# ProductKeys' last output in three column pieces, and the head of Lightning in its last slots

## The chip, the cores and the metric

One Trainium2 chip, eight NeuronCores. One program runs on all eight; cores 0 to 3 compute the first of two sequences, cores 4 to 7 the second, and each core at the end writes its quarter of the sequence. The cores exchange nothing. The metric is the device time in microseconds of the slowest core. A core has a matrix engine (TensorE, PE in the profile), VectorE (DVE), ScalarE (ACT), GpSimd (POOL) and SyncE (SP, which here issues the transfers); each works through its own list of instructions in order, and they wait for each other by semaphores.

## The reference

Eight layers on a tensor of 2 x 1024 tokens x 128, each followed by a residual sum and a normalisation over the 128 columns (mean and variance, `eps` 1e-5). The change touches the end of the second layer (product keys, a mixture of tiny experts) and the beginning of the third (lightning attention):

```
# layer 2, product keys: 8 heads, 32 x 32 = 1024 experts, the best 8 of each head
h = einsum('bnd,bnhkd->bnhk', x, down_embed[indices]);  h = softmax(scores) * gelu_tanh(h)
out = einsum('bnhk,bnhkd->bnd', h, up_embed[indices])
x = layernorm(x + out)
# layer 3, lightning attention: 16 heads, 4 key/value heads of 64, chunks of 128 tokens
q = rope(x @ Wq.T);  k = rope(x @ Wk.T);  v = x @ Wv.T
per chunk: o = ((q k^T) * decay mask) v + (q * q_dec) state
           state = blk_dec * state + (k * k_dec)^T v
x = layernorm(x + o @ Wo.T)
```

## The kernel before, in words

Each core has 1024 tokens in 8 tiles of 128; four tiles are a group of 512. Activations lie twice in memory: `x` with tokens on partitions, `xT` turned.

**ProductKeys** computes all 1024 experts for all tokens (`gelu`, in place), and then a weight for each expert and token. A loop does this in 64 slots, `i = 8 t + h`, for tile `t` and head `h`. In a slot, TensorE makes the ranks of head `i + 2` (two matmuls of 512 columns, L715, called a rank below), and adds the weights of head `i` to a sum over heads (eight transposes, L649, a sum). Between them VectorE turns ranks into weights (L937), from products that GpSimd makes up to six slots ahead (L1030; two of them, slots 58 and 61, VectorE makes itself). A rank waits for the weights of two slots before, a sum for those of its own slot. After head 7 of a tile, VectorE multiplies the sum into `gelu` (L951, the gate), and the first sum of the next tile waits for that gate, as it uses the same banks. Once per tile, at head 4, TensorE builds the next tile's rank table (64 small matmuls, L635, a turn), which ScalarE copies (L802). In slots with `h` 2 and 7 of all tiles but the last, TensorE multiplies constants to keep its clock up (L164, dummies).

When a group's four tiles are gated, eight matmuls of 512 columns over `gelu` give its output (`out_pe`, L674, bank 3). Those of group 0 stand in slots 36 to 43, one in each. Those of group 1 stand behind the loop, all eight, and wait for the gate of tile 7.

**Lightning** starts with group 0's values (four matmuls of 256 columns, L1112, copied by ScalarE at L1217). Then there are ten projections, two of keys and eight of queries, each of them two matmuls of 512 columns (L1122 and L1123: as it is, and with its halves swapped), in two pairs of banks used in turn. VectorE rotates each (L1247, L1250), GpSimd adds the halves (L1306). A projection waits until the one two before it is rotated. Between the projections the norm of ProductKeys' group 1 is done: the residual sum (VectorE, L209), a transpose back (TensorE, L172), statistics (VectorE, L222 to L227), a power (GpSimd, L243), normalisation (VectorE, L235), a transpose forth (TensorE, L182) and a copy (ScalarE, L189). `STATS`, `APPLY`, `FORTH` and `TURN` of the class say at which projection each stands. GpSimd clears the attention's state (L1299) when ProductKeys' output is complete, before its first addition, and SP then loads the next layer's weights.

The order of all this is written out by hand, as the loops show; there is no scheduler.

Of the kernel before, what the change touches and what calls it, by code (L numbers as in the profile page):

```python
# [11 lines left out]
ACT = mybir.ActivationFunctionType  # L12
# [6 lines left out]
P = 128  # L19
# [3 lines left out]
GT = 4  # L23
GW = GT * P
# [401 lines left out]
class ProductKeys:  # L426
# [23 lines left out]
    PAUSES = {2: 8, 7: 4}  # L450
    OWN = (58, 61)
    OUT, Y, BACK, STATS, APPLY, FORTH = 8 * GT + 4, 8 * GT + 14, 8 * GT + 15, 8 * GT + 16, 8 * GT + 17, 8 * GT + 18

# [60 lines left out]
    def pe(self, pe):  # L514
# [150 lines left out]
    def out_pe(self, pe, g, first, count):  # L665

        net = self.net
        if first == 0:
            pe.wait_ge(net["p_gw"], GT * (g + 1))
            pe.wait_ge(net["p_sim_copied"], NT)  # L670
            if g:
                pe.wait_ge(net["xT_done"], NG + g)
        for c in range(first, first + count):
# [389 lines left out]
class Lightning:  # L1063
# [9 lines left out]
    ORDER = (8, 9, 0, 1, 2, 3, 4, 5, 6, 7)  # L1073
    STATS, APPLY, FORTH, TURN = 1, 3, 6, 8

# [25 lines left out]
    def pe(self, pe):  # L1101

        net, bank = self.net, self.net.bank
        xT = net.xT[0]
        pe.wait_ge(net["w2_loaded"], 16 * 12)
        for g in range(NG):
            n = LN[2] + g
            net.group_start(pe, 2, g)
            xg = xT[:, g * GW:(g + 1) * GW]
            for k in range(GT):  # L1110
                t = g * GT + k
                mm = pe.matmul(net.pairs[3][:, k * 2 * P:(k + 1) * 2 * P], xT[:, t * P:(t + 1) * P], self.wv,  # L1112
                               start=True, stop=True)
            mm.then_inc(net["l_v"], 1)
            for p, c in enumerate(self.ORDER):
                i = 10 * g + p
                w, wr = (self.wq[:, c, :], self.wqr[:, c, :]) if c < 8 else (self.wk[:, c - 8, :], self.wkr[:, c - 8, :])
                if i >= 2:
                    pe.wait_ge(net["l_rotated"], i - 1)
                if p == 1:  # L1120
                    pe.wait_ge(net["l_vk_copied"], 2 * g + 1)
                pe.matmul(bank[4 + 2 * (p % 2)], w, xg, start=True, stop=True)  # L1122
                pe.matmul(bank[5 + 2 * (p % 2)], wr, xg, start=True, stop=True).then_inc(net["l_qk"], 1)  # L1123
                if p == 0:
# [5 lines left out]
            pe.wait_ge(net["l_vk_copied"], 2 * (g + 1))  # L1130
            for k in range(GT):
# [27 lines left out]
            mm.then_inc(net["out_ready"], 1)  # L1159

    def turn_keys(self, pe, g):
# [46 lines left out]
    def act(self, act, ch):  # L1208

        net = self.net  # L1210
        net.layer_start(act, 2)
        for g in range(NG):
            act.wait_ge(net["out_ready"], LN[2] + g)
            if g:
                act.wait_ge(net["l_vd"], GT * g - GT * g // 8)
            act.wait_ge(net["l_v"], g + 1)
            act.activation(self.v.rearrange("p a b -> p (a b)"), net.pairs[3][:, :], ACT.Copy) \  # L1217
               .then_inc(net["l_vk_copied"], 1)
            net.norm_act(act, LN[2] + g - 1)
# [11 lines left out]
    def dve(self, dve, ch):  # L1231
# [3 lines left out]
        for g in range(NG):  # L1235
            pos = (g % 2) * GW
            net.norm_dve_y(dve, LN[2] + g - 1, bank=None if g else 3)
            for p, c in enumerate(self.ORDER):
                if p == self.STATS:
                    net.norm_dve_stats(dve, ch, LN[2] + g - 1)  # L1240
                if p == self.APPLY:
                    net.norm_dve_apply(dve, LN[2] + g - 1)
# [51 lines left out]
    def pool(self, pool, ch):  # L1294
# [5 lines left out]
        for g in range(NG):  # L1300
            for p, c in enumerate(self.ORDER):
                if p == 1:
                    net.norm_pool(pool, LN[2] + g - 1)
# [18 lines left out]
    def decayed_values(self, pool, t):  # L1322

        net = self.net
        pool.wait_ge(net["l_vk_copied"], 2 * (t // GT) + 1)
        if t >= 2:
# [1499 lines left out]
def build(nc, io, out):  # L2826

    with ExitStack() as ctx:
        net = Net(nc, ctx)
        layers = [make(net) for make in LAYERS]  # L2830
        query, keys, light, gelu, forget, silu, linear, tasks = layers
        net.keys, net.linear, net.forget = keys, linear, forget
        block = ctx.enter_context(nc.Block())
# [220 lines left out]
```

## Time and profile before

| | us |
|---|---|
| median of 3 runs | 912.48 (909.42 to 931.15) |
| profiled execution | 911.01 |
| its span, on its slowest core (core 4) | 909.2 |
| its spans on all cores | 902.1 to 909.2 |
| TensorE busy | 807.0 (89%) |
| VectorE busy | 566.4 (62%) |
| ScalarE busy | 323.5 (36%) |
| GpSimd busy | 295.6 (33%) |

The span runs from the first to the last instruction of a core; the profiled execution's time is 1.8 us longer. TensorE's busy share includes the passage of a matmul through the array, so overlapping records count as one; a record's listed length is longer than the time until the next one starts. An fp32 matmul is two records.

### The profile page before, as it was taken

What the parts mean: (1) busy time and instruction counts of PE and PEld (TensorE: products, weight loads), DVE (VectorE), ACT (ScalarE), POOL (GpSimd) and SP (SyncE); (2) the same over time, 40 slices, a digit from 0 to 9 for tenths busy, and PEclk for the clock granted to TensorE, in tenths of its full rate; (3) what the DMA queues carried; (4) which work ended last, traced back from release to release, by engine and by line L of the source; (5) the groups of instructions that cost most, each with busy time, mean ns of one, the idle gap of its engine ahead of it and who ended that gap; (6) DMA issues with size and microseconds to landing.
All of it is one profiled execution on the core that took longest, in us unless ns stands there. A gap on an engine that the chain in (4) does not pass through costs nothing.

```text
span 909.2 us, 11658 instructions; the slowest of 8 cores (902.1 to 909.2 us)
## 1 busy us (share of the span) xinstructions
PE 807.0 (89%) x4024; PEld 414.8 (46%) x4052; DVE 566.4 (62%) x1706; ACT 323.5 (36%) x668; POOL 295.6 (33%) x231
## 2 busy tenths in 40 slices
PE   6889888888978989889999998887899989999876
PEld 3456456665755434344433333343343344444343
DVE  1776789999986664752342356567888433632566
ACT  2344524443320111013243362353455653323222
POOL 0002367777763771841000500201000013434320
PEclk9999999999999999999999999989999979999988
DMA  8200600000000600003000042143012000000200
GB/s 231 81 1 17 187 1 1 1 1 2 1 1 1 199 0 1 0 1 120 1 0 1 4 82 28 24 75 60 1 56 104 1 1 1 0 1 0 92 1 6
DMA packets 16628, 31.56 MB, mean 35 GB/s; under 512 B 4926, under 2 KB 13486, under 8 KB 15150
## 3 DMA queue, kind: packets, MB, share of 16 engines
q1 hardware_dynamic: 15802, 30.72, 12.4%
q8 instruction: 32, 0.52, 0.2%
q14 instruction: 26, 0.21, 0.1%
q0 software_dynamic: 768, 0.10, 0.1%
HBM read 28.91 MB, written 1.70 MB: 34 GB/s over the span
## 4 chain that ended last, share of the span: by engine, by line
PE 61%; DVE 22%; issue 8%; POOL 4%; ACT 3%; DMA 1%; POOLq 0%; SPq 0%; DVEq 0%; ACTq 0%
PE banks L1511 7%; PE banks L1526 5%; DVE work L937 4%; PE banks L2310 4%; DVE late_weights L2151 3%; PE banks L2311 3%; PE banks L1947 3%; PE banks L2354 3%; PE banks L1925 3%; PE banks L1906 3%; PE banks L649 2%; PE banks L635 2%; PE banks L1158 2%; PE banks L674 2%; PE banks L1122 2%
## 5 line engine op out<-in xcount | busy, mean ns | idle before, releaser
L1030 POOL TENSOR_TENSOR work<-work 128x1024 f32<-128x1024 f32 x62 | 120.1, 1968 | 53.6 <-DVE work L1008 40.2
L2151 DVE TENSOR_REDUCE late_weights<-banks 128x1 f32<-128x512 f32 (+3 forms) x192 | 94.9, 550 | 17.4 <-PE banks L1908 14.2
L1973 ACT ACTIVATE work<-banks 128x1024 f32<-128x1024 f32 (+3 forms) x96 | 73.6, 809 | 60.6 <-PE banks L1927 45.7
L937 DVE SCALAR_TENSOR_TENSOR work<-banks,work 128x1024 f32<-128x1024 f32 x64 | 76.5, 1213 | 14.6 <-PE banks L715 7.6
L1577 ACT ACTIVATE work<-banks,expert_weights 128x512 f32<-128x512 f32 x68 | 46.2, 686 | 91.7 <-PE banks L1511 91.7
L243 POOL TENSOR_TENSOR rstd<-variance_eps,constants 128x4 f32<-128x4 f32 (+1 forms) x17 | 16.9, 995 | 181.5 <-DVE variance_eps L227 181.4
L1511 PE MATMUL banks<-xT,expert_weights 128*128 128x512 f32 x136 | 74.3, 630 | 1.3 <-ACT work L1577 1.3
L2275 POOL DMA_DIRECT2D work<-late_weights x24 | 12.6, 531 | 180.3 <-DVE late_weights L2148 140.0
L649 PE MATMUL banks<-constants,work 128*128 128x128 f32 x512 | 68.2, 278 | 3.2 <-DVE expert_weights L951 3.1
L649 PEld LDWEIGHTS banks<-constants,work 128*128 128x128 f32 x512 | 60.6, 144 | 17.7 <-issue 7.8
L1906 PE MATMUL banks<-work 96*128 96x512 bf16 (+3 forms) x192 | 58.1, 340 | 6.5 <-DVE late_weights L2176 3.2
L2448 POOL TENSOR_TENSOR work<-work 128x512 f32<-128x512 f32 x32 | 40.5, 1265 | 68.1 <-PE banks L2354 42.6
L1605 DVE TENSOR_TENSOR x_tokens<-work,banks 128x512 f32<-128x512 f32 x40 | 27.4, 686 | 54.5 <-ACT work L1577 54.5
L2417 DVE TENSOR_TENSOR work<-work,banks 128x512 f32<-128x512 f32 x36 | 24.7, 687 | 54.5 <-PE banks L2311 50.8
L715 PE MATMUL banks<-work 128*128 128x512 bf16 x112 | 35.3, 387 | 25.1 <-DVE work L937 23.8
L1925 PE MATMUL banks<-work 128*128 128x512 bf16 (+3 forms) x180 | 46.6, 327 | 3.1 <-DMA work<-late_weights 1.9
L2398 ACT ACTIVATE work<-banks 128x512 f32<-128x512 f32 x36 | 21.5, 597 | 65.1 <-PE banks L2310 65.0
L1947 PE MATMUL banks<-work 128*32 128x512 f32 (+3 forms) x384 | 41.8, 508 | 0.0
L1526 PE MATMUL banks<-x_tokens,expert_weights 128*128 128x512 f32 x80 | 41.2, 598 | 0.0
L2310 PE MATMUL banks<-xT,expert_weights 128*128 128x512 f32 x72 | 40.2, 642 | 0.0
L1906 PEld LDWEIGHTS banks<-work 96*128 96x128 bf16 x192 | 18.5, 100 | 45.4 <-DVE late_weights L2151 26.0
L2311 PE MATMUL banks<-xT,expert_weights 128*128 128x512 f32 x72 | 37.7, 605 | 0.0
(346 smaller groups left out, 1552.0 us busy)
## 6 DMA issues: line engine op xcount, KB each, us to landing
expert_weights<-in_e_w SPq DMA_DIRECT2D x2, 2176.0 KB
late_weights<-in_t_tw SPq DMA_DIRECT2D x1, 2048.0 KB, 9.8
work<-split_q SPq DMA_DIRECT2D x32, 64.0 KB
expert_weights<-in_t_tw SPq DMA_DIRECT2D x1, 2048.0 KB, 7.6
work<-split_k SPq DMA_DIRECT2D x8, 192.0 KB
expert_weights<-in_e_wg SPq DMA_DIRECT2D x1, 1152.0 KB, 7.7
expert_weights<-in_e_wu SPq DMA_DIRECT2D x1, 1152.0 KB, 11.7
expert_weights<-in_e_wd SPq DMA_DIRECT2D x1, 1152.0 KB, 11.7
```

Of the source, the lines that this page charges most:

```text
L649: mm = pe.matmul(net.pairs[3][:, c * P:(c + 1) * P], self.wgt[:, i % self.RING, c * P:(c + 1) * P], net.ident, start=(h == 0 and c % 4 == ...
L937: dve.scalar_tensor_tensor(out=weights, in0=net.pairs[(2, 0)[h % 2]][:, :], scalar=8.0, in1=weights, op0=ALU.is_gt, op1=ALU.mult).then_inc ...
L1030: return engine.tensor_tensor(out=e, in0=bc(fx[:, h, :], 2, PKEYS), in1=bc(ed[:, PH + h, :], 1, PKEYS), op=ALU.mult)
L1511: pe.matmul(bank[4 + i % 2], self.w1[:, c, :], xT[:, g * GW:(g + 1) * GW], start=True, stop=True) \
L1526: pe.matmul(bank[g % 2], self.w2[:, d, :], src, start=(d == 0), stop=False) \
L1906: mm = pe.matmul(bank[:, 0:hi], q, k[:, 0:hi], start=True, stop=True)
L1925: mm = pe.matmul(bank[:, lo:GW], kt, self.qs[r][0:self.ROWS, g, h, lo:GW], start=True, stop=True)
L1947: mm = pe.matmul(net.bank[self.PV_BANK][32 * q:32 * q + 32, lo:GW], self.v[:, at:at + 32], self.e[:, n % 2, q, lo:GW], start=(j == 0), sto ...
L1973: act.activation(self.e[:, n % 2, 2 * pair:2 * pair + 2, lo:GW], net.pairs[2 + pair][:, :].rearrange("p (q t) -> p q t", q=2)[:, :, lo:GW] ...
L2151: dve.reduce_max(self.m[:, r, 2 * it + half, h:h + 1], bank[:, 0:width], AX.X).then_inc(net["f_unit_read"], 1)
L2310: pe.matmul(bank[4 + 2 * (i % 2)], self.wg[:, c, :], xg, start=True, stop=True).then_inc(net["e2_gate"], 1)
L2311: pe.matmul(bank[5 + 2 * (i % 2)], self.wu[:, c, :], xg, start=True, stop=True).then_inc(net["e2_up"], 1)
```

## The change

ProductKeys' output of group 1 is made in three column pieces by a new function, `ahead_pe`: tiles 4 and 5 (256 columns) in slots 53 to 56 and tile 6 (128 columns) in slots 57 to 60, two matmuls in each of these slots; tile 7 (128 columns) behind the loop. Lightning's values of group 0 are made in slots 59 and 61, into bank 2 instead of banks 6 and 7, and copied in two parts. The two matmuls of Lightning's projection 0 are put round the last sum. In Lightning's group 0 the residual sum, the transpose back, the statistics and the normalisation stand one projection later, as their places are counted from a projection that is now early. Group 1 keeps its order. ScalarE's wait for the layer's output before the first copy of values is gone.

```diff
+    AHEAD = ((GT, 2, (53, 54, 55, 56)), (GT + 2, 1, (57, 58, 59, 60)))
+    VALUES = (59, 61)
...
+                for first, tiles, slots in self.AHEAD:
+                    if i in slots:
+                        for c in (2 * slots.index(i), 2 * slots.index(i) + 1):
+                            self.ahead_pe(pe, first, tiles, c)
+                if i in self.VALUES:
+                    net.light.values_pe(pe, 0, self.VALUES.index(i), net.bank[2])
+                if i + 2 == NT * PH:
+                    net.light.project_pe(pe, 0, 0, 0)
...
-        self.out_pe(pe, NG - 1, 0, 8)
+        net.light.project_pe(pe, 0, 0, 1)
+        for c in range(8):
+            self.ahead_pe(pe, NT - 1, 1, c)
+
+    def ahead_pe(self, pe, first, tiles, c):
+
+        net = self.net
+        if c == 0:
+            pe.wait_ge(net["p_gw"], first + tiles)
+            pe.wait_ge(net["p_sim_copied"], NT)
+            pe.wait_ge(net["xT_done"], NG + NG - 1)
+        at = (first - GT) * P
+        mm = pe.matmul(net.bank[3][:, at:at + tiles * P], self.up[:, c, :],
+                       self.gelu[:, c, first * P:(first + tiles) * P], start=(c == 0), stop=(c == 7),
+                       skip_group_check=True)
+        if first + tiles == NT and c == 7:
+            mm.then_inc(net["out_ready"], 1)
...
-    STATS, APPLY, FORTH, TURN = 1, 3, 6, 8
+    COPIED = (2, 4)
+    BACK, STATS, APPLY, FORTH, TURN = (1, 0), (2, 1), (4, 3), 6, 8
...
+            for p in range(len(self.ORDER)):
+                for turned in range(2):
+                    if g or p:
+                        self.project_pe(pe, g, p, turned)
+                if p == self.BACK[g]:
                     net.norm_pe_back(pe, n - 1)
...
+    def values_pe(self, pe, g, part, bank):
...
+        if g == 0:
+            pe.wait_ge(net["w2_loaded"], 16 * 12)
+            pe.wait_ge(net["p_nqT_copied"], NT)
+            if part:
+                pe.wait_ge(net["l_vk_copied"], 1)
+        for k in range(2):
+            t = g * GT + 2 * part + k
+            mm = pe.matmul(bank[:, k * 2 * P:(k + 1) * 2 * P], xT[:, t * P:(t + 1) * P], self.wv,
+                           start=True, stop=True)
+        mm.then_inc(net["l_v"], 1)
+
+    def project_pe(self, pe, g, p, turned):
...
+        if i >= 2:
+            pe.wait_ge(net["l_rotated"], i - 1)
+        if i == 0:
+            pe.wait_ge(net["p_weights"], NT * PH - 1)
+        if i == 1:
+            pe.wait_ge(net["p_gw"], NT)
+        if p == 1:
+            pe.wait_ge(net["l_vk_copied"], self.COPIED[g])
+        pe.matmul(net.bank[4 + 2 * (p % 2)], w, xg, start=True, stop=True)
...
-            net.norm_dve_y(dve, LN[2] + g - 1, bank=None if g else 3)
             for p, c in enumerate(self.ORDER):
+                if p == self.BACK[g]:
+                    net.norm_dve_y(dve, LN[2] + g - 1, bank=None if g else 3)
```

TensorE, in slots 52 to 54 of ProductKeys' loop, from the turn of tile 7 on. Before (L715 is a rank, L649 a sum):

```order
L635 MATMUL banks23<-work 64x128 x64
L715 MATMUL banks01<-work 128x512 x2
L649 MATMUL banks67<-constants,work 128x128 x8
L715 MATMUL banks45<-work 128x512 x2
L649 MATMUL banks67<-constants,work 128x128 x8
```

The same place in the change (the turn is now L661, the rank L739, the sum L675, a piece of the output L622):

```order
L661 MATMUL banks23<-work 64x128 x64
L739 MATMUL banks01<-work 128x512 x2
L675 MATMUL banks67<-constants,work 128x128 x8
L622 MATMUL banks23<-expert_weights,late_weights 128x256 x2
L739 MATMUL banks45<-work 128x512 x2
L675 MATMUL banks67<-constants,work 128x128 x8
```

Behind each sum of slots 53 to 56 now stand two matmuls of 256 columns, ahead of the next slot's rank.

TensorE, from slot 61 to Lightning's projection 1. Before (the sums of slots 61 to 63 in one row, then the output, the values and projection 0):

```order
L715 MATMUL banks01<-work 128x512 x2
L649 MATMUL banks67<-constants,work 128x128 x24
L674 MATMUL banks23<-expert_weights,late_weights 128x512 x8
L1112 MATMUL banks67<-late_weights,xT0 128x256 x4
L1122 MATMUL banks45<-xT0,late_weights 128x512
L1123 MATMUL banks45<-xT0,late_weights 128x512
L172 MATMUL banks23<-constants,yT 128x128 x4
L1122 MATMUL banks67<-xT0,late_weights 128x512
```

The same place in the change (values L1189, projection L1209 and L1199):

```order
L739 MATMUL banks01<-work 128x512 x2
L675 MATMUL banks67<-constants,work 128x128 x8
L1189 MATMUL banks23<-late_weights,xT0 128x256 x2
L675 MATMUL banks67<-constants,work 128x128 x8
L1209 MATMUL banks45<-xT0,late_weights 128x512
L675 MATMUL banks67<-constants,work 128x128 x8
L1199 MATMUL banks45<-xT0,late_weights 128x512
L622 MATMUL banks23<-expert_weights,late_weights 128x128 x8
L1209 MATMUL banks67<-xT0,late_weights 128x512
L1199 MATMUL banks67<-xT0,late_weights 128x512
L172 MATMUL banks23<-constants,yT 128x128 x4
```

Of the output, only tile 7 is left behind the last sum; the values' second half and projection 0 stand ahead of it, and the transpose back has moved behind projection 1.

VectorE, from the last gate to the statistics, with what each row waits for. Before:

```order
L951 TENSOR_TENSOR expert_weights<-banks,expert_weights 128x8x128 [waits p_gelu,p_summed]
L209 SCALAR_TENSOR_TENSOR yT<-banks,xT 128x512 [waits out_ready,w2_loaded]
L1247 TENSOR_TENSOR work<-banks,late_weights 128x512 [waits l_qk]
L1250 TENSOR_TENSOR work<-banks,late_weights 128x512
L222 BN_STATS stats<-banks 128x6 [waits y_tokens]
```

In the change (the gate is L975, a rotation L1302 and L1305):

```order
L975 TENSOR_TENSOR expert_weights<-banks,expert_weights 128x8x128 [waits p_gelu,p_summed]
L1302 TENSOR_TENSOR work<-banks,late_weights 128x512 [waits l_qk,w2_loaded]
L1305 TENSOR_TENSOR work<-banks,late_weights 128x512
L209 SCALAR_TENSOR_TENSOR yT<-banks,xT 128x512 [waits out_ready]
L1302 TENSOR_TENSOR work<-banks,late_weights 128x512 [waits l_qk]
L1305 TENSOR_TENSOR work<-banks,late_weights 128x512
L222 BN_STATS stats<-banks 128x6 [waits y_tokens]
```

The rotation of projection 0 now stands ahead of the residual sum, and that of projection 1 ahead of the statistics.

## Rows read from the trace of the kernel before

**Rows 1.** The page, chain that ended last: share of the span by engine.
```profile
PE 61%; DVE 22%; issue 8%; POOL 4%; ACT 3%; DMA 1%; POOLq 0%; SPq 0%; DVEq 0%; ACTq 0%
```

**Rows 2.** Windows: length, busy of PE, PEld, DVE, ACT, POOL; clock; DMA share, GB/s.
```profile
270.30:287.35 17.05, 14.91 (x109) 11.69 (x110) 14.20 (x12) 0.60 (x1) 10.33 (x5) 1.00 0.00 1
287.35:288.65 1.30, 0.00 (x0) 0.00 (x0) 1.23 (x1) 0.00 (x0) 0.00 (x0) 1.00 0.00 0
...
299.24:308.94 9.70, 9.55 (x25) 4.07 (x24) 8.85 (x23) 0.00 (x0) 6.71 (x6) 1.00 1.01 312
```

**Rows 3.** Chain of waits, last gate to projection 6: start, length, what.
```profile
287.37 1.24 DVE expert_weights L951
288.65 7.13 PE banks L674 x16
295.79 1.73 PE banks L1112 x8
...
299.27 0.69 DVE work L1247
...
308.94 0.86 PE banks L1122 x2
```

**Rows 4.** Chain of waits, slots 37 and 38, and a later dummy group.
```profile
225.22 0.43 PE banks L715 x2
225.65 0.87 PE banks L649 x8
226.53 0.86 PE banks L674 x2
...
229.55 0.86 PE banks L164 x4
```

**Rows 5.** One line's records: min/median/max ns, first and last start.
```profile
L547 PEld LDWEIGHTS banks<-work,late_weights x32: 186/192/192, 77.0 to 80.4; 128*128 128x128 f32 x32
L547 PE MATMUL banks<-work,late_weights x32: 275/275/377, 77.0 to 80.5; 128*128 128x128 f32 x32
```

**Rows 6.** Timeline: start, length, engine, what [idle before it, and who ended that].
```profile
260.84 0.60 ACT L189 ACTIVATE xT<-banks 128x512 f32<-128x512 f32 x1 [1.27 <-PE banks L182]
...
279.40 0.38 PE L715 MATMUL banks<-work 128*128 128x512 bf16 x1 [1.14 <-DVE work L937]
...
281.30 1.37 DVE L1030 TENSOR_TENSOR work<-work 128x1024 f32<-128x1024 f32 x1
...
282.70 3.49 DVE L937 SCALAR_TENSOR_TENSOR work<-banks,work 128x1024 f32<-128x1024 f32 x3
...
297.63 1.02 ACT L1217 ACTIVATE work<-banks 128x1024 f32<-128x1024 f32 x1 [26.68 <-PE banks L1112]
```

**Rows 7.** Chain of waits, statistics and rotation in Lightning's head.
```profile
300.56 0.81 DVE stats L222 x4
...
301.97 0.59 DVE work L1247
302.56 0.61 DVE work L1250
```

**Rows 8.** Timeline, Lightning's head: clearing the state, the power, the normalisation.
```profile
295.91 1.81 POOL L1299 MEMSET work<- 128x2048 f32 x1 [14.33 <-PE banks L674]
...
302.05 1.02 POOL L243 TENSOR_TENSOR rstd<-variance_eps,constants 128x4 f32<-128x4 f32 x1 [0.15 <-DVE variance_eps L227]
...
304.35 1.36 DVE L235 TENSOR_SCALAR x_tokens<-banks,moments,rstd 128x128 f32<-128x128 f32 x4
```

**Rows 9.** Groups by line, 262 to 320 us: busy, mean ns; idle before.
```profile
L1306 POOL TENSOR_TENSOR work<-work 128x512 f32<-128x512 f32 x10 | 12.6, 1271 | 6.1 <-DVE work L1250 6.0
```

**Rows 10.** Cores: span and mean granted clock.
```profile
core 4: 909.2 us, clock 0.974
core 5: 902.1 us, clock 0.982
```

**Rows 11.** Windows, one low stretch of core 4 (columns as in rows 2).
```profile
739.38:750.75 11.38, 10.69 (x26) 5.57 (x25) 5.92 (x45) 4.59 (x6) 2.25 (x3) 0.56 0.00 1
```

More of the change, by code:

```diff
@@ L670, in out_pe @@
             pe.wait_ge(net["p_sim_copied"], NT)
-            if g:
-                pe.wait_ge(net["xT_done"], NG + g)
         for c in range(first, first + count):
@@ L1104, in pe @@
         xT = net.xT[0]
-        pe.wait_ge(net["w2_loaded"], 16 * 12)
         for g in range(NG):
             n = LN[2] + g
[L1108 to L1124, printed above, removed]
+            if g:
+                for part in range(2):
+                    self.values_pe(pe, g, part, bank[6 + part])
+            for p in range(len(self.ORDER)):
[3 more added lines that the diff above has]
+                if p == self.BACK[g]:
                     net.norm_pe_back(pe, n - 1)
@@ L1129, in pe @@
                     self.turn_keys(pe, g)
-            pe.wait_ge(net["l_vk_copied"], 2 * (g + 1))
+            pe.wait_ge(net["l_vk_copied"], self.COPIED[g] + 1)
             for k in range(GT):
@@ L1159, in pe @@
             mm.then_inc(net["out_ready"], 1)
+    def values_pe(self, pe, g, part, bank):
+        net = self.net
+        xT = net.xT[0]
+        if part == 0:
+            net.group_start(pe, 2, g)
+        if g == 0:
[9 more added lines that the diff above has]
+    def project_pe(self, pe, g, p, turned):
+        net = self.net
+        xg, c, i = net.xT[0][:, g * GW:(g + 1) * GW], self.ORDER[p], 10 * g + p
+        w, wr = (self.wq[:, c, :], self.wqr[:, c, :]) if c < 8 else (self.wk[:, c - 8, :], self.wkr[:, c - 8, :])
+        if turned:
+            pe.matmul(net.bank[5 + 2 * (p % 2)], wr, xg, start=True, stop=True).then_inc(net["l_qk"], 1)
+            return
+        if i >= 2:
[7 more added lines that the diff above has]
+        pe.matmul(net.bank[4 + 2 * (p % 2)], w, xg, start=True, stop=True)
     def turn_keys(self, pe, g):
@@ L1210, in act @@
         net = self.net
-        net.layer_start(act, 2)
         for g in range(NG):
-            act.wait_ge(net["out_ready"], LN[2] + g)
             if g:
+                act.wait_ge(net["out_ready"], LN[2] + g)
                 act.wait_ge(net["l_vd"], GT * g - GT * g // 8)
-            act.wait_ge(net["l_v"], g + 1)
-            act.activation(self.v.rearrange("p a b -> p (a b)"), net.pairs[3][:, :], ACT.Copy) \
-               .then_inc(net["l_vk_copied"], 1)
+                act.wait_ge(net["l_v"], 4)
+                act.activation(self.v.rearrange("p a b -> p (a b)"), net.pairs[3][:, :], ACT.Copy) \
+                   .then_inc(net["l_vk_copied"], 1)
+            else:
+                for part in range(2):
+                    act.wait_ge(net["l_v"], part + 1)
+                    act.activation(self.v[:, 2 * part:2 * part + 2, :].rearrange("p a b -> p (a b)"), net.bank[2], ACT.Copy) \
+                       .then_inc(net["l_vk_copied"], 1)
             net.norm_act(act, LN[2] + g - 1)
@@ L1236, in dve @@
             pos = (g % 2) * GW
-            net.norm_dve_y(dve, LN[2] + g - 1, bank=None if g else 3)
             for p, c in enumerate(self.ORDER):
-                if p == self.STATS:
+                if p == self.BACK[g]:
+                    net.norm_dve_y(dve, LN[2] + g - 1, bank=None if g else 3)
+                if p == self.STATS[g]:
                     net.norm_dve_stats(dve, ch, LN[2] + g - 1)
-                if p == self.APPLY:
+                if p == self.APPLY[g]:
                     net.norm_dve_apply(dve, LN[2] + g - 1)
@@ L1301, in pool @@
             for p, c in enumerate(self.ORDER):
-                if p == 1:
+                if p == self.STATS[g]:
                     net.norm_pool(pool, LN[2] + g - 1)
@@ L1324, in decayed_values @@
         net = self.net
-        pool.wait_ge(net["l_vk_copied"], 2 * (t // GT) + 1)
+        pool.wait_ge(net["l_vk_copied"], self.COPIED[t // GT])
         if t >= 2:
@@ L2831, in build @@
         query, keys, light, gelu, forget, silu, linear, tasks = layers
-        net.keys, net.linear, net.forget = keys, linear, forget
+        net.keys, net.light, net.linear, net.forget = keys, light, linear, forget
         block = ctx.enter_context(nc.Block())
```

## The prediction

> **What bounds the kernel now.** I read the chain of waits first, then its stretch from the last turn of ProductKeys to the last projection of Lightning's first group, then the windows, and the timeline of single instructions for prices. The chain is TensorE's for 61% of the span [rows 1], so what counts is how long TensorE is held in the stretch that the change touches.
>
> That stretch has two halves. In the loop, from the end of the last turn (270.30) to the end of the last sum (287.35), TensorE is shown busy for 14.91 of 17.05 us and VectorE for 14.20 [rows 2]: the two take turns at being late, and neither is full. A rank that waits 1.14 us for VectorE's weights is such a place [rows 6]. From the last gate on, almost everything is a single file [rows 3]: the gate takes 1.24 us on VectorE with TensorE empty; then the eight output matmuls of 512 columns take 7.13, with VectorE, ScalarE and GpSimd idle; then the values 1.73 and the first projection another 1.72; and only at 299.27 does VectorE rotate the first projection. From there to 308.94 (projection 6) VectorE is the bound, busy 8.85 of 9.70 us [rows 2]; behind that TensorE is. The granted clock is 1.00, the 2.4 GHz level, throughout [rows 2].
>
> **What the change does to the loop.** Prices on TensorE, as time until the next instruction may start: a rank 0.43, a sum 0.87, a 512-column fp32 matmul 0.86, four dummies 0.86 [rows 4]; a 256-column fp32 matmul 1.73 / 4 = 0.43 [rows 3]. The 128-column fp32 matmul with fresh weights stands elsewhere in the kernel: 32 records (16 matmuls) start between 77.0 and 80.5, so 3.5 / 31 = 0.113 us a record and 0.23 a matmul [rows 5]. Below, half a 256-column one would be 0.215; above, a record might cost the 0.19 us that its weight load is listed with [rows 5], so 0.38. I take 0.23, since those rows have the same form and a new weight for each matmul.
>
> In slots 53 to 63 TensorE has nine ranks (3.87), eleven sums (9.57) and four dummies (0.86): 14.30 us in a stretch of 17.05, so 2.75 us are waits. Added ahead of the last sum's end:
> - tiles 4 and 5, slots 53 to 56: 8 x 0.43 = 3.44
> - tile 6, slots 57 to 60: 8 x 0.23 = 1.84
> - the values, slots 59 and 61: 4 x 0.43 = 1.72
> - the first half of projection 0, slot 62: 0.86
>
> That is 7.86 us, and 22.16 in all. VectorE has nine weights at 1.16 (three in 3.49), two products at 1.37 [rows 6] and a gate at 1.24 in that time, 14.4 us; so TensorE becomes the bound and the old 2.75 us of waits are filled. The nearest precedent is in this trace: when group 0's output went through slots 36 to 43, rank, sum and output matmul followed each other without a gap, 0.43 + 0.87 + 0.86 = 2.16 us a slot [rows 4]. The gate of tile 6, for which the sum of slot 56 waits, now starts while TensorE does two pieces, the dummies and a rank (2.15 us), longer than the 1.24 it takes. The last sum then ends at 270.30 + 0.16 + 22.16 = 292.62 instead of 287.35: **5.27 us later**.
>
> Edits that I cost at nothing: the pieces wait for the gates of tiles 5 and 6, which the sums of slots 48 and 56 already waited for, and for a copy of ScalarE that ended at 261.44 [rows 6]. The two copies of the values fall into 26.68 us in which ScalarE had nothing to do [rows 6]; without that cover the second values matmul would wait about a copy (0.6). GpSimd's last two products wait for the sums of slots 56 and 57, later than before but still some slots ahead of their use. SP's next loads wait for the layer's output, which as shown below comes at the same time.
>
> **Behind the loop.** The last gate ends at 292.62 + 0.02 + 1.24 = 293.88; the second half of projection 0 (0.86) runs beside it. Tile 7 takes 8 x 0.23 = 1.84: the output is complete at 295.76, against 295.79 before. So the output itself gains nothing: 5.3 us later into the gate, 5.3 us shorter out of it. The gain is in what is already done by then: the values (1.73), both halves of projection 0 (1.72), and its rotation, which VectorE does at 293.9 to 295.2, under tile 7.
>
> From there VectorE is the bound again. Projection 1 runs 295.76 to 297.48. VectorE: sum with the residual at 295.9 (0.69, before the projection is ready); rotation 1 from 297.5, 0.69 + 0.60; statistics 301.97 - 300.56 = 1.41; rotations 2 and 3 at 0.59 + 0.61 [rows 7]; normalisation 1.36 [rows 8]; rotation 4 at 1.20: 297.5 + 1.3 + 1.4 + 2.4 + 1.4 + 1.2 = 305.2. Projection 6 waits for rotation 4, so it starts at 305.2 against 308.94: 3.7 us earlier. GpSimd is no later: clearing the state (1.81 from 295.9), two sums (1.27 each, the second behind rotation 1) and the power (1.02) end at about 301.4, while normalisation wants it at 302.6 [rows 8, 9]. I take 0.3 off for some eight hand-overs between engines that I counted at nothing, at the 0.04 us between the gate's end (288.61) and the first output matmul (288.65) [rows 3]: **3.4 us gained**, which the rest of the program, released by semaphores alone, passes on.
>
> The profiled execution took 911.0 us, so the prediction is 911.0 - 3.4 = **907.6 us**. The runs shown have their median at 912.48 and their lowest at 909.42; the profiled one lies between, and I use it.
>
> **The rule that speaks against the pieces.** The rows of 16 fp32 matmuls of 128 columns give 0.113 us a record although a weight load is listed with 0.19 [rows 5]. The Trainium skill, page TensorE: Matmul & The Clock Gate, section Back-to-back issue gap, says that the spacing of matmuls is set by both the load and the matmul, which would punish short pieces. With loads of 0.19 as the limit, sixteen pieces would cost 16 x 0.38 = 6.1 us instead of 3.7, and 2.4 of the 3.4 us would be gone; that is the second case below.
>
> **The rivals.**
> 1. *As worked out*, 0.58: 907.6, and 906 to 909.5 with the spread between executions.
> 2. *The short pieces cost more, or the old waits stay*, 0.19. Pieces at 0.38: 907.6 + 2.4 = 910.0. If instead none of the 2.75 us of waits were filled, because TensorE takes its queue in order and each piece only pushes the next rank back: 910.4. For it: ranks did wait for VectorE up to 1.14 us [rows 6]. Against: the gapless slots of group 0 [rows 4] and the spacing in [rows 5].
> 3. *Slower, by the clock*, 0.13. All cores do the same work, yet core 4 took 909.2 us at a mean clock of 0.974 and core 5 902.1 at 0.982 [rows 10]; 0.008 of clock went with 7.1 us. Low stretches such as 0.56 at 739 to 751 us [rows 11] are where it is lost. The change shifts all that follows Lightning's start by some 3 us and leaves other gaps at its head; a slowest core with a mean clock lower by 0.004 costs 3.5 us (911.1, no gain), one lower by 0.008 costs 7.1 (914.7). It decides for slower from 0.004 on. Against it: eight cores with different spells already set the maximum, so it should not move far.
> 4. *More gain, by the same lever the other way*, 0.10: 0.002 to 0.004 of clock more on the slowest core, 904 to 906.
>
> That the change doesn't do what it says is excluded by the order of instructions, which has the pieces, values and projection in their slots and no new wait on an engine that is late.
>
> The range takes cases 1 and 2 whole, the part of case 3 up to 912, and case 4 from 904.5: **904.5 to 912.0**. A measurement of this kernel can tell about 2%, 18 us, from no change; no case reaches that, so faster 0.01, within 2% 0.98, slower 0.01.
>
> **What would show it.** Right: output matmuls of 256 and 128 columns in slots 53 to 60 with no gaps on TensorE between the last turn and the last sum, that stretch grown from 17.05 to about 22.3 us; about 1.9 us between the last gate and the end of tile 7; VectorE rotating projection 0 before the residual sum; projection 6 starting about 35.0 us behind the end of the last turn, where it was 38.6. Wrong: 128-column records spaced at 0.19 us; TensorE waiting for VectorE in slots 57 to 62; VectorE waiting for GpSimd at normalisation; or a stretch from the turn to projection 6 shorter by 3 us and more, with a span that is not.

## The result, and the profile after

The changed kernel took 908.56 us (median of 20 executions, the lowest 907.3); the kernel before, run beside it, 911.69 (20 executions, the lowest 908.82). The ratio is **0.9972, with an interval of 0.9964 to 0.998**: 2.6 us gained (1.8 to 3.3), far within 2%. The forecast was 907.6. Two later sets gave the same: 0.9968 (0.9953 to 0.9983) and 0.9969 (0.9959 to 0.9978). Executions far above these (up to 1013 us, of both kernels and in later sets too) have a lower granted clock on one die wherever the cores are on record, and are left out of the ratios.

The page after: busy time, share of the span and instructions of each engine, and the chain's shares (the chain's answers to [rows 1]).

```profile
span 907.2 us, 11725 instructions; the slowest of 8 cores (898.2 to 907.2 us)
...
PE 805.6 (89%) x4055; PEld 415.9 (46%) x4084; DVE 566.4 (62%) x1706; ACT 323.6 (36%) x669; POOL 294.9 (33%) x231
...
PE 59%; DVE 24%; issue 8%; POOL 5%; DMA 2%; ACT 2%; SPq 0%; POOLq 0%; DVEq 0%; ACTq 0%
```

Nobody's work changed by much: TensorE 805.6 us for 807.0, VectorE 566.4 as before. What changed is when it is done. These are the windows of the changed kernel (core 2), from the end of the last turn to the last sum's end, then the last gate, tile 7, and on to projection 6; columns as in [rows 2], which they answer.

```profile
272.18:294.49 22.31, 22.05 (x150) 18.40 (x154) 14.32 (x12) 1.79 (x3) 9.75 (x5) 1.00 0.00 1
294.49:295.81 1.32, 0.87 (x3) 0.04 (x1) 1.27 (x2) 0.00 (x0) 0.00 (x0) 1.00 0.00 0
295.81:297.87 2.06, 2.06 (x17) 2.06 (x18) 1.15 (x2) 0.00 (x0) 0.00 (x0) 1.00 0.00 0
297.87:307.31 9.44, 9.29 (x25) 3.76 (x24) 8.25 (x23) 0.00 (x0) 7.81 (x6) 1.00 0.77 234
```

The first stretch has grown from 17.05 to 22.31 us, and TensorE now fills 22.05 of it (before 14.91 of 17.05) while VectorE's 14.2 stay 14.3. The gate's 1.3 us have 0.87 of a projection beside them, and tile 7's 2.06 have 1.15 us of VectorE's rotation beside them; before, both engines stood in single file there.

The chain of waits of the same core (start us, length us, what), which answers [rows 3]:

```profile
268.22 3.96 PE banks L661 x64
...
273.59 0.86 PE banks L622 x4
274.45 0.43 PE banks L739 x2
274.89 0.87 PE banks L675 x8
...
283.15 0.45 PE banks L622 x4
...
287.10 0.87 PE banks L1189 x4
...
292.76 0.86 PE banks L1209 x2
293.62 0.89 PE banks L675 x8
...
294.54 1.23 DVE expert_weights L975
...
295.81 2.05 PE banks L622 x16
...
303.57 1.12 PE banks L1209 x2
...
307.31 1.13 PE banks L1209 x2
```

Piece (L622), rank (L739) and sum (L675) follow each other without a gap. The 0.26 us that TensorE's busy time lacks (22.31 - 22.05) lie at three ranks of which this core's trace has one record instead of two; the sums behind them start on time, and on core 0 those three places have no gap.

From the end of the last turn, in us (the starts are those of TensorE's own records):

| | before | after | forecast for after |
|---|---|---|---|
| last sum ends | 17.05 | 22.31 | 22.32 |
| output complete | 25.49 | 25.69 | 25.46 |
| projection 3 starts | 32.92 | 29.40 | |
| projection 4 starts | 34.74 | 31.39 | |
| projection 6 starts | 38.48 | 35.13 | 35.0 |

For the kernel before, the forecast has projection 6 at 308.94, 38.64 us after the turn. That is a row of the chain, which begins where the matmul before it is through the array [rows 3]; TensorE started projection 6 0.16 us earlier, as its timeline shows:

```profile
308.78 1.02 PE L1122 MATMUL banks<-xT,late_weights 128*128 128x512 f32 x2
```

### The profile page after: what moved, and what is told of

It is laid out like the page before. It is cut to its first block, busy times and chain, and to the rows that moved or that the text cites. A ratio compares the mean times of both kernels' runs of the same rounds, so it can differ in the third digit from the quotient of the medians.

```text
span 907.2 us, 11725 instructions; the slowest of 8 cores (898.2 to 907.2 us)
## 1 busy us (share of the span) xinstructions
PE 805.6 (89%) x4055; PEld 415.9 (46%) x4084; DVE 566.4 (62%) x1706; ACT 323.6 (36%) x669; POOL 294.9 (33%) x231
## 4 chain that ended last, share of the span: by engine, by line
PE 59%; DVE 24%; issue 8%; POOL 5%; DMA 2%; ACT 2%; SPq 0%; POOLq 0%; DVEq 0%; ACTq 0%
PE banks L1566 6%; PE banks L1581 5%; DVE work L961 4%; PE banks L2365 4%; DVE late_weights L2206 3%; PE banks L2409 3%; PE banks L2366 3%; PE banks L2002 3%; PE banks L1980 3%; PE banks L1961 3%; PE banks L675 2%; PE banks L661 2%; DVE work L1028 2%; PE banks L1173 2%; PE banks L1209 2%
## 5 line engine op out<-in xcount | busy, mean ns | idle before, releaser
L1566 PE MATMUL banks<-xT,expert_weights 128*128 128x512 f32 x136 | 75.1, 637 | 0.7 <-ACT work L1632 0.7
L675 PE MATMUL banks<-constants,work 128*128 128x128 f32 x512 | 67.6, 275 | 2.6 <-DVE expert_weights L975 2.6
L675 PEld LDWEIGHTS banks<-constants,work 128*128 128x128 f32 x512 | 59.9, 142 | 17.3 <-issue 7.0
L739 PE MATMUL banks<-work 128*128 128x512 bf16 x111 | 35.5, 391 | 22.5 <-DVE work L961 21.1
L2453 ACT ACTIVATE work<-banks 128x512 f32<-128x512 f32 x36 | 21.5, 597 | 65.1 <-PE banks L2365 65.1
L2365 PE MATMUL banks<-xT,expert_weights 128*128 128x512 f32 x72 | 39.8, 635 | 0.0
L2409 PE MATMUL banks<-work,expert_weights 128*128 128x512 f32 x72 | 37.5, 608 | 0.9 <-POOL work L2503 0.9
```

The costliest lines, as they stand in the source:

```text
L675: mm = pe.matmul(net.pairs[3][:, c * P:(c + 1) * P], self.wgt[:, i % self.RING, c * P:(c + 1) * P], net.ident, start=(h == 0 and c % 4 == ...
L1566: pe.matmul(bank[4 + i % 2], self.w1[:, c, :], xT[:, g * GW:(g + 1) * GW], start=True, stop=True) \
L2365: pe.matmul(bank[4 + 2 * (i % 2)], self.wg[:, c, :], xg, start=True, stop=True).then_inc(net["e2_gate"], 1)
L2409: pe.matmul(bank[g % 2], self.wd[:, d, :], src, start=(d == 0), stop=False) \
```

## The experiments

All lengths are counted, as in the table, from the end of ProductKeys' last turn. The theory: TensorE takes its list in order, the added work first fills waits that were there (2.75 us by the forecast) and then adds its whole length; the gain is what is already done when the output comes. The rival that mattered: short pieces cost more, or the waits stay. The times given for the first four kernels are of single executions.

### The pieces alone

The kernel before, with `ahead_pe` and its slots, and nothing of Lightning moved:

```diff
+    AHEAD = ((GT, 2, (53, 54, 55, 56)), (GT + 2, 1, (57, 58, 59, 60)))
...
-        self.out_pe(pe, NG - 1, 0, 8)
+        for c in range(8):
+            self.ahead_pe(pe, NT - 1, 1, c)
```

> The kernel before with only the output's three column pieces; values and projections stay where they were. Two lengths are read, from the end of the last turn: to the end of the last sum (17.05 before, 22.31 with the whole change) and to the start of projection 6 (38.64 and 35.13). Theory (TensorE has 2.75 us of waits in the loop, which moved work fills, and after that every us of work costs a us): the pieces' 5.28 us fill what they can, last sum at 19.7, tile 7 about 2.0 us behind the gate, projection 6 at 36.2 (2.4 earlier than before). Rival (waits stay, work only changes its place): last sum at 22.3, projection 6 at 38.8, no gain. Rival (the whole gain is the values and projection 0 done early): no gain here either, whatever the last sum does.

Chain of waits of this kernel (core 2):

```profile
267.70 3.96 PE banks L655 x63
...
284.76 1.22 DVE work L1050
...
288.77 2.63 PE banks L669 x24
...
291.43 1.24 DVE expert_weights L971
...
292.71 2.05 PE banks L616 x16
...
302.19 1.29 PE banks L1142 x2
```

The last sum ends 19.74 us after the turn (291.40 - 271.66; expected 19.7), 2.69 later than before, where 5.28 us of pieces (3.44 + 1.84) were added: 2.59 us went into the old waits. These are all that there were: the forecast's 14.30 us of TensorE's rows, the 5.28 added and the 0.16 that its sum adds make 19.74. So TensorE is full with the pieces alone. The chain does pass through VectorE (its row of 1.22 us, and on to a rank at 288.39), but that rank again has one record of two, and the sums of slots 57 to 61 start every 1.75 us without a break (281.60 to 288.61). The output is complete at 23.10, 2.4 us sooner than before, and projection 3 starts at 30.53 for 32.92, also 2.4 sooner. From 302 us on this execution had a granted clock of 0.81 (below), so the rows behind projection 3 (projection 6 was expected at 36.2 and starts at 36.90), and its time of 910.77 us (912.37 for the kernel before beside it), say nothing finer.

### Lightning's head alone

The changed kernel, without pieces in the loop; the output stands whole behind the second half of projection 0:

```diff
-    AHEAD = ((GT, 2, (53, 54, 55, 56)), (GT + 2, 1, (57, 58, 59, 60)))
+    AHEAD = ()
...
-        for c in range(8):
-            self.ahead_pe(pe, NT - 1, 1, c)
+        pe.wait_ge(net["xT_done"], NG + NG - 1)
+        self.out_pe(pe, NG - 1, 0, 8)
```

> The changed kernel with the output of group 1 whole again behind the loop; values and projection 0 early as in the change. Theory: their 2.58 us fill waits in part, last sum at 18.6 after the end of the last turn, projection 6 at 36.7 (1.9 earlier than before); the two halves of the change together (2.4 and 1.9) promise more than the whole gave (3.5), because both fill the same 2.75 us of waits. Rival (waits stay): last sum at 19.6, projection 6 at 37.7.

Chain of waits (core 4):

```profile
265.99 3.96 PE banks L661 x63
...
287.71 0.87 PE banks L675 x8
288.58 0.86 PE banks L1199 x2
289.45 0.50 issue
289.95 7.11 PE banks L698 x16
...
302.76 1.12 PE banks L1209 x2
```

The last sum ends at 18.63 (expected 18.6): 2.58 us were added (values 1.72, half a projection 0.86) and 1.58 appear. Only 1.0 us was free, because the work stands from slot 59 on and the longest wait of the kernel before lies ahead of it, still there (TensorE's timeline, a rank waiting for VectorE's weights):

```profile
279.05 0.38 PE L739 MATMUL banks<-work 128*128 128x512 bf16 x1 [1.14 <-DVE work L961]
```

TensorE then waits 0.50 us for the gate that the other half does not cover. Projection 3 starts at 30.81, 2.1 us sooner than before, projection 6 at 36.55 (expected 36.7), 1.9 sooner. It took 910.55 us. Counted at projection 3, the two halves of the change by themselves give 2.4 and 2.1 us, together 4.5, but the whole gives 3.5: both live on the same waits, and the 1.0 us that the head fills by itself is not there when the pieces have filled it.

### Four dummies fewer, and one matmul more in four slots

The changed kernel without the dummies of slot 55, and the changed kernel with one fp32 matmul of 512 columns more in each of slots 55 to 58:

```diff
-                if h in self.PAUSES and t + 1 < NT and i != self.BACK:
+                if h in self.PAUSES and t + 1 < NT and i not in (self.BACK, 55):
```

```diff
+                if 55 <= i <= 58:
+                    pe.matmul(net.bank[2], self.up[:, 0, :], net.xT[1][:, 0:GW], start=True, stop=True)
```

> The changed kernel without the four dummies of slot 55 (0.86 us of TensorE). Theory (TensorE is the bound from the last turn to the last sum): last sum at 21.5 instead of 22.31, projection 6 at 34.4 instead of 35.13; a tenth or two may come back as a wait for the gate of tile 6, which the dummies helped to cover. Rival (the slots go at VectorE's pace): still 22.3. Rival (the dummies hold the clock): granted clock under 1.00 in the stretch, and the last sum later than 22.3.

> The changed kernel with one more fp32 matmul of 512 columns (0.86 us) in each of slots 55 to 58, into a bank whose contents nobody reads at that time. Theory (TensorE full): all 3.44 us appear, last sum at 25.75 and projection 6 at 38.6 after the end of the last turn, which is where the kernel before has it. Rival (waits left in these slots): part of it is absorbed, last sum under 25.

Chain without the dummies (core 3):

```profile
267.70 3.96 PE banks L661 x63
...
278.73 0.11 issue
278.84 1.06 PE banks L675 x8
...
293.47 1.24 DVE expert_weights L975
```

Chain with the added matmuls (core 7):

```profile
267.43 3.96 PE banks L663 x64
...
278.01 0.86 PE banks L598 x2
...
297.19 1.24 DVE expert_weights L977
...
306.23 1.25 PE banks L1211 x2
```

Taking away 0.86 us brought 0.54: the last sum ends at 21.77 (expected 21.5). The other 0.3 us came back where the forecast had said that cover could be lost: the first sum of the last tile now waits for the gate of tile 6 (0.11 of "issue", and the sum takes 1.06 for 0.87; by the timeline the gate ends at 278.70 and the sum starts at 278.84). Projection 6 starts at 34.57 (expected 34.4). Adding 4 x 0.86 = 3.44 brought 3.47: the last sum at 25.78 (expected 25.75), projection 4 at 34.84 where it was 31.39. So in the changed loop each microsecond added on TensorE costs a microsecond, while of the work added to the loop before, 2.6 us were free. TensorE is the bound there, but by little: of 0.86 us taken away, 0.54 came back as time. The kernels took 909.91 and 912.8 us.

### Both kernels once more, the same stretch on every core

The two kernels were run again, without an edit, on another chip than the four experiments above.

> The kernel before once more, unedited, for its trace on this chip beside the others of this set. In four traces of the experiments the granted clock fell to 0.81 at about 302 to 320 us, with the projections of Lightning at 1.05 us a pair of records instead of 0.86; neither the first trace of this kernel nor that of the changed one had it. Theory (it belongs to the chip and the load, not to the change): it appears here too, at the same place of the program, and the lengths ahead of it are those of the first trace, 17.05 and 34.9 us from the end of the last turn to the last sum's end and to projection 4. Rival (the edits call it up): clock 1.00 here.

> The changed kernel, unedited, on the same chip. Theory: 22.3 us from the end of the last turn to the last sum's end, projection 4 at 31.4, and 2 to 4 us less than the kernel before as a whole, with or without a stretch at 0.81 of the clock behind that. Rival (a lower clock in Lightning's head eats the gain, since TensorE is then the bound there): no gain as a whole.

Timeline, the last turn and the last group of output matmuls of Lightning, before (core 3) and after (core 0): start, length, engine, what.

```profile
265.79 4.03 PE L635 MATMUL banks<-work 128*64 128x128 bf16 x64
...
410.36 7.13 PE L1158 MATMUL banks<-work,late_weights 128*128 128x512 f32 x16
```

```profile
265.60 4.03 PE L661 MATMUL banks<-work 128*64 128x128 bf16 x64
...
406.96 7.13 PE L1173 MATMUL banks<-work,late_weights 128*128 128x512 f32 x16
```

From the last turn's start to the last output of Lightning: 144.57 us before, 141.36 after. On all eight cores it is 144.55 to 144.60 before and 141.32 to 141.38 after, in both traces of before and all three of after. **The local gain is 3.2 us on every core**; the forecast was 3.4. In the whole time 2.6 (1.8 to 3.3) arrive at the first result, 2.9 (1.5 to 4.3) and 2.8 (2.0 to 3.7) in the two later sets. 3.2 lies within each of these, so nothing need have been lost behind Lightning; and these intervals could not show a loss of some tenths. The low clock that the forecast for the kernel before expected at 302 to 320 us was not there (1.00 on all cores, in both kernels); the last section takes that up.

### Pieces where VectorE is late

The loop is full from slot 53 on; the waits are elsewhere. Slots 47 to 50 hold the norm of ProductKeys' group 0, for which TensorE waits on VectorE. The first two pairs of pieces of tiles 4 and 5 can go to slot 50, behind four dummies instead of eight, and slot 55's dummies then go too:

```diff
-    AHEAD = ((GT, 2, (53, 54, 55, 56)), (GT + 2, 1, (57, 58, 59, 60)))
+    AHEAD = ((GT, 2, (50, 50, 55, 56)), (GT + 2, 1, (57, 58, 59, 60)))
...
-                if h in self.PAUSES and t + 1 < NT and i != self.BACK:
-                    net.keep_clock(pe, 2, self.PAUSES[h])
+                if h in self.PAUSES and t + 1 < NT and i not in (self.BACK, 55):
+                    net.keep_clock(pe, 2, 4 if i == self.FORTH else self.PAUSES[h])
+                for first, tiles, slots in self.AHEAD:
+                    for k, slot in enumerate(slots):
+                        if i == slot:
+                            self.ahead_pe(pe, first, tiles, 2 * k)
+                            self.ahead_pe(pe, first, tiles, 2 * k + 1)
```

The loop over the pieces has moved behind the dummies; its old place is left out here. A second kernel has this edit and also drops the dummies of slots 39 and 42 (`i not in (self.BACK, 39, 42, 55)`).

> The changed kernel with half of the first piece moved further: four matmuls of 256 columns in slot 50, where TensorE waited 1.0 us for VectorE, with four dummies there instead of eight; the other four in slots 55 and 56, where they cover the gate of tile 6; no dummies in slot 55. Theory (TensorE is the bound only from the last turn on, and idle ahead of it): 1.73 and 0.86 us leave that stretch, last sum at 19.9 after the end of the last turn instead of 22.31, the turn itself no later, projection 4 at 29.0; as a whole 2.4 us less than the changed kernel, 5.5 less than before (ratio 0.994). Rival (work ahead of the turn delays the turn): the turn begins up to 1.7 us later and half the gain is lost. Rival (fewer dummies, lower clock): a granted clock of 0.5 for some 3.4 us near slot 50.

> The one before, and no dummies in slots 39 and 42 either, which stand between the output matmuls of group 0 in a stretch without gaps (2.59 us of TensorE). Theory: turn 6 to turn 7 (23.15 us apart before) comes down to 21.5 to 22.3, where VectorE's work of a tile is the bound (tiles without an output: 21.5), so 0.9 to 1.6 us less than the one before it. Rival (VectorE is the bound there already): no change. Rival (clock): slots 44 to 50 have less work on TensorE, a granted clock of 0.5 begins earlier, and it is slower.

(The forecasts count the turns from one: their turns 6, 7 and 8 are those of tiles 5, 6 and 7 here.)

The first took 905.92 us, ratio to before 0.9965 (0.9951 to 0.9978), so the expected 0.994 was missed. In the stretch itself all went as expected: the last sum at 20.04 (expected 19.9), projection 4 at 29.11 (expected 29.0). But ahead of it something was given back. From the turn of tile 6 to that of tile 7 before and after take 24.21 to 24.37 us on every core; here four cores take 24.21 to 24.22 and four 25.04 to 25.28. That explains about 0.9 of the 2.3 us between 0.994 and 0.9965; the rest stays open. Windows of core 3, one that lost (columns as in [rows 2]):

```profile
251.00:254.00 3.00, 1.26 (x5) 0.75 (x6) 3.00 (x5) 0.78 (x3) 2.94 (x3) 0.77 0.00 0
254.00:257.00 3.00, 2.62 (x12) 1.75 (x11) 2.96 (x7) 0.35 (x2) 1.90 (x1) 0.50 0.00 0
257.00:260.00 3.00, 3.00 (x16) 2.47 (x15) 2.98 (x3) 1.45 (x7) 0.00 (x0) 0.59 0.00 0
```

TensorE is busy for 1.26 of 3 us, waiting for VectorE, and the granted clock falls to 0.50, the 1.2 GHz level; when the pieces come in the third window, it is full at 0.59 and falls behind. On core 0, which kept 0.95 in that window, the spacing is 24.21. Cores 4 and 7 have 1.00 all the way to the turn; why the clock falls on some cores and not on others these traces don't show.

Without the dummies of slots 39 and 42 the time is 905.65 (median of the executions in the ratio), ratio 0.9955 (0.9942 to 0.9968). The turns of tiles 5 and 6 stand 22.53 us apart for 23.14: 0.6 of the 0.85 to 1.65 us that were expected, and three cores still lose about 1 us in the next spacing. By these intervals neither kernel can be told from the change (0.9953 to 0.9983 in this set); the change's median beside them, of the executions in its ratio, is 907.26, so a gain of 1 to 2 us is likely but not shown.

### Dummies in the waits instead

The last kernel is the second of these with dummies exactly where TensorE waits: eight behind the transposes of the norm in slot 47 (of the slots with `h` 7 the one that has no dummies in the kernel before, by `i != self.BACK`), four in slot 48.

```diff
                     net.norm_pe_back(pe, LN[1])
+                    net.keep_clock(pe, 3, 8)
+                if i == self.STATS:
+                    net.keep_clock(pe, 3, 4)
```

> The last version with eight dummies in slot 47 and four in slot 48, into bank 3, where TensorE waits 2.7 us for the statistics. In the two versions with early pieces the spacing of turns 7 and 8 was 24.2 us on some cores and 25.0 to 25.3 on others, and one that had 25.1 had two stretches at half the clock there, one that had 24.2 only one. Theory (idle TensorE in slots 47 and 48 brings the half clock, which with four pieces in slot 50 now delays the turn): no granted 0.5 in this stretch, the spacing 24.2 on all eight cores, and up to 0.9 us less as a whole than the version before it; ratio to the kernel before 0.994. Rival (twelve dummies themselves delay ranks): spacing over 24.4 on all cores. Rival (the half clock comes from something earlier): as before, some cores at 25.

> The changed kernel once more, beside the version above. Theory: 2.5 to 3.3 us less than the kernel before, and 1.5 to 3 us more than the version above.

The same windows of core 3, and core 5's timeline of the last turn and Lightning's last output:

```profile
251.00:254.00 3.00, 1.37 (x9) 0.69 (x8) 3.00 (x6) 0.87 (x3) 2.88 (x2) 1.00 0.00 0
254.00:257.00 3.00, 2.61 (x19) 1.68 (x17) 2.97 (x7) 0.28 (x2) 1.97 (x2) 1.00 0.00 0
257.00:260.00 3.00, 2.42 (x19) 1.77 (x18) 3.00 (x3) 1.74 (x9) 0.00 (x0) 1.00 0.00 0
```

```profile
265.38 4.03 PE L665 MATMUL banks<-work 128*64 128x128 bf16 x64
...
404.42 7.13 PE L1177 MATMUL banks<-work,late_weights 128*128 128x512 f32 x16
```

The clock is 1.00 in all three windows, TensorE has slack in the third (2.42 of 3.00), and the spacing is 24.22 us on all eight cores. From the turn to Lightning's last output it is 139.04 us for 144.57, 5.5 less than before and 2.3 less than the change; with the 0.6 us that the dropped dummies of slots 39 and 42 give ahead of it, 6.1 less than before. It took **904.1 us, ratio to before 0.9935 (0.9921 to 0.9949)**, where the change in the same set has 906.87 and 0.9969 (0.9959 to 0.9978): 5.9 us less than before, and the intervals of the two do not touch, so this version beats both kernels. It differs from the version above in the twelve dummies alone, so they are what brings the spacing back (in the trace of the change from the same set, six of eight cores still have 0.50 for a time in that wait); what they gain in time by themselves the intervals (0.9942 to 0.9968, 0.9921 to 0.9949) leave open.

## Why the prediction was right, point by point

- **The last sum 5.27 us later.** Measured 5.26 (22.31 - 17.05). The sum of TensorE's rows plus "the waits are filled" held to 0.01 us, which is partly luck. The 0.16 that the forecast adds without a row is the gap behind the turn (270.30 to 270.46), where the trace has one record of a rank instead of two, so TensorE did not wait there. What the sum really lacks is the passage of the last sum through the array, of nearly the same size: its row has 1.04 us, and the next matmul starts after 0.88. Either way the 2.75 us of waits contain these 0.16, so 2.59 us could be filled, and were. The two experiments that add and remove work show the reason: one for one above the old waits, less than one for one once VectorE is next.
- **Pieces at 0.43 and 0.23.** The chain has 0.86 for four records of 256 columns and 0.45 for four of 128, so 0.43 and 0.225 a matmul. In the source view of the changed kernel (min/median/max ns, first and last start) the weight loads of the pieces are listed as long as in [rows 5]:

```profile
L622 PEld LDWEIGHTS banks<-expert_weights,late_weights x48: 186/192/192, 273.3 to 297.5; 128*128 128x128 f32 x48
```

  The 128-column records start every 0.113 us (0.45 / 4) all the same. The Trainium skill (TensorE: Matmul & The Clock Gate, Back-to-back issue gap) has load and matmul set the spacing together, pipelined; this trace agrees that they overlap, and a load's listed length is not a limit. The costlier pieces of the second case (910.0) fell with these rows, its unfilled waits (910.4) with the 22.31.
- **The gate of tile 6 is covered.** It was, with less to spare than the 0.91 us of the forecast (2.15 - 1.24): of 0.86 us of dummies taken away in front of it, 0.32 came back as a wait, so some 0.54 was to spare.
- **The output gains nothing by itself.** Forecast 25.46 after the turn, measured 25.69. Tile 7 took 2.05 us, not 1.84: the eight matmuls start nearly as priced (TensorE goes on to projection 1 after 1.89), but for VectorE, which waits for the last of them, its passage through the array counts as well. This 0.2 us was mis-sized, but it costs nothing: projection 1 starts at 25.52 (forecast 25.46), and VectorE, done with the residual sum, still waits 1.03 us for it.

```profile
299.62 0.69 DVE L1302 TENSOR_TENSOR work<-banks,late_weights 128x512 f32<-128x512 f32 x1 [1.03 <-PE banks L1199]
```

- **The gain is what was ready: values, projection 0, its rotation.** So it was; VectorE rotated under tile 7 (1.15 us in its window), and projection 6 starts at 35.13 (forecast 35.0, before 38.48). GpSimd was not waited for: the chain goes through VectorE alone.
- **The total.** The rows gave 3.7 us at projection 6; with 0.3 taken off for hand-overs the forecast was 3.4. Measured are 3.35 at the start of projection 6, 3.2 from the end of its two matmuls on, and still 3.2 at Lightning's last output. The half microsecond under 3.7 has three parts. Projection 6 of the kernel before was read 0.16 too late. VectorE's rotation 1 begins at 27.44, not 27.2, mostly because it waits for the passage of projection 1's last matmul (1.88 us from the first start to the last end, priced 1.72). And projection 6 now comes behind a wait, where its first matmul takes 0.96 us until the next starts, for 0.85 before. The 0.3 covered most of this by its size and not by its reason: the hand-overs that the forecast had in mind take 0.02 to 0.04 us each on this path, and the kernel before has them too. That part was luck.
- **The third and fourth case (the clock).** The slowest cores of the two first traces have mean clocks of 0.977 (after) and 0.974 (before), which by the forecast's own price would have been the fourth case. But in the two later sets the slowest core's clock, averaged over the executions in the ratio, is 0.9751 before and 0.9752 after, and 0.9759 and 0.9758; and three sets give the same gain. No sign of either case; single executions differ in where the low spells lie, and so a single trace could not have told.

The time alone would have proved little, since the range of 904.5 to 912.0 also holds the 911 of no gain; it is the lengths on all cores that bear the mechanism out. The forecast of the time was right because the bound in that stretch could be summed from rows, and not because the whole program was understood: the 1 us between 907.6 and 908.56 is within what sets of executions differ by (the kernel before had medians of 911.69, 910.62 and 910.0).

## What to carry to other kernels

Where two engines take turns at being late, add up the in-order engine's work in the stretch and compare it with the stretch's length: the difference is what added work can get for free, once, if it stands where the waits are (2.6 us for the pieces from slot 53 on, 1.0 for the head from slot 59 on), and two edits that both live on it do not add up. Look for the next waits before more work is moved into a place that is full: half of the first piece in a slot where TensorE waited for VectorE, and four dummies less, took 2.3 us more out of the stretch. And where work is moved into a wait, keep TensorE busy ahead of it, or it may run at the lower clock, as it did on half of the cores here.

## What was not expected of the hardware

A low clock in a wait cost next to nothing until work stood behind it: in the kernels before and after, most cores have a clock of 0.50 for some of the time between the turns of tiles 6 and 7, and these are 24.21 to 24.37 us apart on every core. With pieces in slot 50 the cores with a clock of 0.50 to 0.59 there lost 0.8 to 1.1 us. Twelve dummies in the wait took it away altogether: 1.00 and 24.22 us on all eight cores.

In the traces of the first four experiments the granted clock falls to 0.81 on all eight cores, for a part of the stretch from 300 to 328 us that differs from core to core, and there a projection's matmul takes about 1.05 us for 0.86. Windows of the kernel with the pieces alone, and of the changed kernel (core 2 of both), at the start of the program and in Lightning's head:

```profile
20.00:32.00 12.00, 10.09 (x22) 4.73 (x23) 6.11 (x13) 3.29 (x6) 0.00 (x0) 0.81 0.48 161
302.50:307.00 4.50, 4.50 (x10) 1.80 (x9) 3.71 (x9) 0.00 (x0) 3.30 (x3) 0.81 1.02 309
```

```profile
20.00:32.00 12.00, 9.74 (x47) 6.30 (x46) 6.56 (x12) 2.99 (x5) 0.00 (x0) 1.00 0.85 191
302.50:307.00 4.50, 4.39 (x11) 1.57 (x9) 4.50 (x10) 0.00 (x0) 3.46 (x3) 1.00 0.99 274
```

Neither level of the clock gate is 0.81; the Trainium skill (TensorE: Matmul & The Clock Gate, Seeing it yourself) names a limiter that holds a die at 13/16, which is 0.8125. By the Trainium skill it holds while the load lasts; here all eight cores go on, yet in these four traces a spell ends after about 15 us at the most, and the clock is 1.00 again. All eight other traces (of the kernel before, of the changed one and of the last three edits) have 1.00 in that place.

The edits do not bring it. The same four traces have such spells between 17 and 36 us too, on 30 of their 32 cores, and most again near 100 to 118 us, where all these programs still run the same instructions: the edits begin in slot 53, near 270 us. The four ran on one chip, and none of them was run in another set, so whether the chip or the moment brings it stays open. For reading these traces it means that lengths are compared ahead of such a spell only, as was done above.
